# A new order of work in the seam between two passes, two banks for relative products, and convolution passes without a loop

### What does this kernel compute?

```python
def helper(x, i):
    x = x + _swin(_ln(x, ln1g[i], ln1b[i]), Wqkv[i], Wout[i], bout[i], Wrel[i], rcb[i], rpb[i], pos)
    h = _ln(x, ln2g[i], ln2b[i]) @ W1[i].T + b1[i]
    h = jax.nn.relu(_dwconv(h, Wdw[i], bdw[i]))
    return x + h @ W2[i].T + b2[i]

def _swin(x, Wqkv, Wout, bout, Wrel, rcb, rpb, pos):
    ...
    content = jnp.einsum('bhwtd,bhwsd->bhwts', q + rcb[None, :, None, None, :], k) * DKEY ** (-0.5)
    rel_logits = jnp.einsum('bhwtd,hpd->bhwtp', q + rpb[None, :, None, None, :], rel_k)
    attn = jax.nn.softmax(content + _rel_shift(rel_logits), axis=-1)
    out = jnp.einsum('bhwts,bhwsd->bhwtd', attn, v)
    ...
```

### What was edited?

In `BETWEEN` the last values jobs and the feed-forward jobs alternate (V4 H4 V5 H5 V6 H6 V7 H7); R0 to R3 stand between the jobs Q4 to Q7 and behind them, no longer among the F jobs; B0 to B3 stand behind X2. Relative products 0 to 4 use banks 6 and 7 in turn, the others bank 0. `USUM_AT` goes from 12 to 17, and the load of the residual then waits for GpSimd's sums and not for TensorE's. Waits are moved accordingly. The loops over the convolution passes become straight code on TensorE, ScalarE, VectorE and GpSimd.

```diff
...
 
 
 END_KINDS = "OANXHMYFB"
-BETWEEN = jobs("T0 O0 O1 T1 A0 O2 O3 T2 T3 A1 N0 A2 A3 Q0 Q1 X0 Q2 N1 Q3 X1 N2 N3 X2 P0 P1 V0 H0 P2 X3 V1 H1 "
-               "P3 H2 V2 V3 H3 P4 V4 V5 H4 V6 V7 H5 M0 M1 H6 H7 Q4 Q5 Y0 Y1 Q6 M2 Q7 R0 M3 Y2 B0 B1 B2 B3 "
-               "p0 F0 R1 p1 Y3 F1 R2 p2 F2 R3 p3 F3 R4")
+BETWEEN = jobs("T0 O0 O1 T1 A0 O2 O3 T2 T3 A1 N0 A2 A3 Q0 Q1 X0 Q2 N1 Q3 X1 N2 N3 X2 B0 B1 B2 B3 P0 P1 V0 H0 P2 X3 V1 "
+               "H1 P3 H2 V2 V3 H3 P4 V4 H4 V5 H5 V6 H6 V7 H7 M0 M1 Q4 R0 Q5 Y0 R1 Q6 Y1 M2 R2 Q7 M3 Y2 R3 "
+               "p0 F0 p1 Y3 F1 p2 F2 R4 p3 F3")
 END = [j for j in BETWEEN if j[0] in END_KINDS]
 START = jobs("n0 n1 n2 n3") + [j for j in BETWEEN if j[0] not in END_KINDS]
 
...
 REL_AT = {5: 0, 6: 1, 7: 2, 8: 4, 9: 5, 10: 6, 11: 6, 12: 8, 13: 9, 14: 10, 15: 10}
 V_DVE = 6
 PARTS_AT = 0
+RELS_IN_SEAM = 5
 PARTS_DONE = 4
 STATS_AT = 6
 USTATS_AT = 2
 UNORM_AT = 7
-USUM_AT = 12
+USUM_AT = 17
 TABLES_AT = 5
 TABLES_REL = 1 + max(m for m, at in REL_AT.items() if at < TABLES_AT)
 NORM_AT = 13
...
                 elif c == 0:
                     pe.wait_ge(xT_taken.sem, xT_taken.at(it, b + 1))
                 if k == NB:
+                    pe.wait_ge(v_act.sem, v_act.at(it, 6))
+                    pe.wait_ge(v_dve.sem, v_dve.of(it, lt, V_DVE))
+                if k == NB + 1:
                     pe.wait_ge(v_act.sem, v_act.at(it, NW // 4))
-                    pe.wait_ge(v_dve.sem, v_dve.of(it, lt, V_DVE))
                 if k >= 2:
                     pe.wait_ge(q_taken.sem, q_taken.of(it, lt, k - 1))
                 nc.tensor.matmul(ps[2 * (k % 2)][:, :], wqc if lt is None else wq[c], xT[:, blk(b)], start=True, stop=True).then_inc(q_ready.sem, 1)
...
                                             start=True, stop=True, skip_group_check=True)
                 last.then_inc(v_ready.sem, 1)
             if job == "R":
-                if k == 0:
-                    pe.wait_ge(q_taken.sem, q_taken.of(it, lt, CH * NB - 1))
-                if k == 1:
+                if k == 0 and after:
+                    pe.wait_ge(h_taken.sem, h_taken.at(lt - 1, CH * NB))
+                pe_rel(pe, it, lt, k)
+                if k == 4:
                     pe.wait_ge(q_taken.sem, q_taken.of(it, lt, CH * NB))
                     pe.wait_ge(k_taken.sem, k_taken.of(it, lt, CH * NB))
-                pe_rel(pe, it, lt, k)
 
         def pe_outputs(pe, c, b, bank):
 
...
                                                 start=False, stop=c == CH - 1, skip_group_check=True)
                 last.then_inc(f_ready.sem, 1)
 
+        def rel_bank(n):
+            return ps[6 + n % 2 if n < RELS_IN_SEAM else 0]
+
         def pe_rel(pe, it, lt, n):
 
             hp, tb = divmod(n, NB)
...
                 pe.wait_ge(q1_dve.sem, q1_dve.at(lt, 2 * (hp // 2 + 1)))
                 pe.wait_ge(q2_copied.sem, q2_copied.at(lt, 32 * (hp // 2 + 1)))
                 pe.wait_ge(q3_placed.sem, q3_placed.at(lt, 2 * (hp // 2 + 1)))
-            if n >= 1:
+            if n > RELS_IN_SEAM:
                 pe.wait_ge(rel_taken.sem, rel_taken.at(lt, n))
+            elif 2 <= n < RELS_IN_SEAM:
+                pe.wait_ge(rel_taken.sem, rel_taken.at(lt, n - 1))
             for j in range(TB):
                 t = tb * TB + j
-                dst = ps[0][:, j * NW:(j + 1) * NW]
+                dst = rel_bank(n)[:, j * NW:(j + 1) * NW]
                 for i, (r, q) in enumerate(((RA, QA), (RB, QA), (RC, QC))):
                     last = nc.tensor.matmul(dst, r[:, hp, 2 * (WIN - 1 - t):2 * (2 * WIN - 1 - t)], q[:, hp // 2, hp % 2, t, :],
                                             start=i == 0, stop=i == 2, skip_group_check=True)
...
                 for m in rels[:1]:
                     pe_rel(pe, it, lt, m)
                 if n == USUM_AT and p:
-                    pe.wait_ge(rel_taken.sem, rel_taken.at(lt, NSTEP))
+                    pe.wait_ge(oT_taken.sem, oT_taken.of(it, lt, NB))
                     pe_usum(pe, p - 1)
                 if n < NSTEP and lt is None:
                     pe_conv_scores(pe, it, n)
...
                     if n == 3 and lt is None:
                         pe.wait_ge(x2_ready.sem, x2_ready.at(it, 0))
                     if n == 3 and lt is not None:
+                        pe.wait_ge(rel_taken.sem, rel_taken.at(lt, RELS_IN_SEAM))
                         pe.wait_ge(v_act.sem, v_act.at(it, NW // 4))
                         pe.wait_ge(v_dve.sem, v_dve.of(it, lt, V_DVE))
                     pe_values(pe, it, lt, n - 3)
...
                     b = n - NORM_AT
                     if b == 0:
                         pe.wait_ge(rel_taken.sem, rel_taken.at(lt, NSTEP))
-                        if p:
-                            pe.wait_ge(usum_taken.sem, usum_taken.at(p - 1, 2))
                     if b >= 1:
                         pe.wait_ge(oT_taken.sem, oT_taken.of(it, lt, b))
                     pe_outputs(pe, 0, b, ps[0])
...
                         pe_start(pe, it + 1, None, job, k, True)
 
             if pairs > 1:
-                with pe.Fori(0, pairs - 1) as b0:
+                for b0 in range(pairs - 1):
                     conv(b0, CONV_BETWEEN)
             conv(pairs - 1, CONV_END)
             if layers:
...
             hp, tb = divmod(n, NB)
             act.wait_ge(rel_ready.sem, rel_ready.at(lt, n + 1))
             nc.scalar.activation(relT[hp % 2][:, :, tb * TB:(tb + 1) * TB],
-                                 ps[0][:, :].rearrange("p (t w) -> p w t", w=NW), ACT.Copy)\
+                                 rel_bank(n)[:, :].rearrange("p (t w) -> p w t", w=NW), ACT.Copy)\
                 .then_inc(rel_taken.sem, 1)
 
         def act_outputs(act, it, lt, c, b, bank, v_bias):
...
             if job == "B" and p is not None:
                 if k == 0:
                     dve.wait_ge(tt_in.sem, tt_in.at(p, 32))
+                dve.wait_ge(xn2_ready.sem, xn2_ready.at(it, k + 1))
                 part = tt[:, k * TPB:(k + 1) * TPB, :].rearrange("p n c -> p (n c)")
                 nc.vector.tensor_tensor(xb, xb, part, ALU.add).then_inc(tt_added.sem, 1)
             if job == "M":
...
                     if p:
                         sp.wait_ge(u_ready.sem, u_ready.at(p - 1, NB))
                         store_xr(u_scr, p - 1, stored_u)
-                        sp.wait_ge(usum_ready.sem, usum_ready.at(p - 1, 2))
+                        sp.wait_ge(u_added.sem, u_added.at(p - 1, 2))
                         sp.wait_ge(stored_u, p * 32)
                     else:
                         sp.wait_ge(stored_a, pairs * 32 + lt * 96)
...
```

More of the change, by code:

```diff
@@ L966, in _ @@
             if pairs > 1:
-                with act.Fori(0, pairs - 1) as b0:
+                for b0 in range(pairs - 1):
                     conv(b0, CONV_BETWEEN)
@@ L1351, in _ @@
             if pairs > 1:
-                with dve.Fori(0, pairs - 1) as b0:
+                for b0 in range(pairs - 1):
                     made = conv(b0, Own(dve, dve_own, OWN_ROW + OWN_GN + b0 * OWN0), CONV_BETWEEN)
@@ L1492, in _ @@
             if pairs > 1:
-                with pool.Fori(0, pairs - 1) as b0:
+                for b0 in range(pairs - 1):
                     conv(b0, Own(pool, pool_own, 1 + b0 * 5), CONV_BETWEEN)
```

### What did one profiled run look like?

How to read it: one execution, slowest core, us unless ns; L and a number is a source line. 1 busy time by engine, 2 the same in 40 slices (tenths; PEclk the granted TensorE clock), 3 DMA queues, 4 the chain that set the end, 5 groups by cost and what they waited for, 6 DMA issues and landing times. The chain is left out here.

```text
span 4731.2 us, 167210 instructions
## 1 busy us (share of the span) xinstructions
PE 4307.5 (91%) x69348; PEld 3454.2 (73%) x69348; DVE 3680.9 (78%) x8729; ACT 2187.4 (46%) x3902; POOL 1050.4 (22%) x1269
## 2 busy tenths in 40 slices
PE   7999799999998999999989999999998998999687
PEld 5777577777776777777777777777777777777465
DVE  6888778777777877777777877777878888887556
ACT  3334345545544545554444545454444444444333
POOL 4444211111111111111111111111112222222455
PEclk9999799999999999999989999999999999999899
DMA  2222211111121111111211111112121222222253
GB/s 68 71 71 66 53 47 49 51 48 51 47 54 42 51 48 51 48 48 47 54 42 47 49 50 52 48 47 54 42 55 53 58 64 64 64 60 69 65 145 94
DMA packets 401316, 271.03 MB, mean 57 GB/s; under 512 B 20381, under 2 KB 382613, under 8 KB 400629
## 3 DMA queue, kind: packets, MB, share of 16 engines
q1 hardware_dynamic: 380149, 194.00, 14.6%
q10 hardware_dynamic: 20480, 67.13, 5.7%
HBM read 125.01 MB, written 68.94 MB: 41 GB/s over the span
## 5 line engine op out<-in xcount | busy, mean ns | idle before, releaser
L1157 DVE TENSOR_REDUCE mx<-ps 128x8 f32<-128x512 f32 x640 | 439.3, 686 | 426.8 <-PE ps L604 379.3
L552 PE MATMUL ps<-QA,RA 128*128 128x32 bf16 x8192 | 675.0, 177 | 41.4 <-ACT kE L853 25.9
L552 PEld LDWEIGHTS ps<-QA,RA 128*128 128x128 bf16 x8192 | 628.1, 96 | 93.9 <-issue 54.4
L552 PE MATMUL ps<-QC,RC 128*128 128x32 bf16 x8192 | 669.6, 176 | 3.1 <-issue 2.9
L552 PE MATMUL ps<-QA,RB 128*128 128x32 bf16 x8192 | 669.5, 176 | 3.1 <-issue 3.0
L1413 POOL TENSOR_SCALAR rstd<-mv 128x4 f32<-128x4 f32 x320 | 85.1, 266 | 2503.6 <-DVE mv L1043 2311.8
L552 PEld LDWEIGHTS ps<-QA,RB 128*128 128x128 bf16 x8192 | 628.8, 96 | 3.7 <-issue 2.0
L552 PEld LDWEIGHTS ps<-QC,RC 128*128 128x128 bf16 x8192 | 626.7, 96 | 4.5 <-issue 4.4
L927 ACT ACTIVATE PT<-ps 128x512 f32<-128x512 f32 x640 | 381.3, 596 | 490.8 <-PE ps L616 490.8
L629 PE MATMUL ps<-Vd,PT 128*64 128x66 f32 (+1 forms) x10240 | 445.1, 231 | 23.0 <-DVE osb L1174 22.1
L1161 DVE TENSOR_TENSOR S<-ps,mx 128x512 f32<-128x512 f32 x640 | 442.6, 692 | 21.9
(11 more groups left out here) (179 smaller groups left out, 9336.1 us busy)
## 6 DMA issues: line engine op xcount, KB each, us to landing
xs<-a_scr SPq DMA_DIRECT2D x64, 512.0 KB, 4.2
xr<-a_scr SPq DMA_DIRECT2D x64, 512.0 KB, 4.3
a_scr<-xr SPq DMA_DIRECT2D x48, 512.0 KB, 3.3
t_scr<-xr SPq DMA_DIRECT2D x32, 512.0 KB, 4.0
QC<-QA ACTq DMA_DIRECT2D x64, 256.0 KB, 3.8
QA<-QA ACTq DMA_DIRECT2D x64, 256.0 KB, 3.4
QC<-kE ACTq DMA_DIRECT2D x64, 256.0 KB, 3.8
QA<-kE ACTq DMA_DIRECT2D x64, 256.0 KB, 3.7
```

The source lines that it names most:

```text
L552: last = nc.tensor.matmul(dst, r[:, hp, 2 * (WIN - 1 - t):2 * (2 * WIN - 1 - t)], q[:, hp // 2, hp % 2, t, :], start=i == 0, stop=i == 2, ...
L1157: own.made(nc.vector.tensor_reduce(mx[:, n % 2, :], bank, AX_X, ALU.max))
```

### How fast was the old version?

| | |
|---|---|
| time, median of 3 runs | 4722.15 us (4719.59 to 4722.88) |
| profiled execution | 4733.1 us, span 4731.2 us |
| TensorE matmuls busy | 4307.5 us, 91% |
| VectorE busy | 3680.9 us, 78% |
| ScalarE busy | 2187.4 us, 46% |
| GpSimd busy | 1050.4 us, 22% |
| mean granted TensorE clock | 0.961 |

### What was predicted before the run?

The layers' 32 passes take most time, and TensorE loses its time in the seams between them. 87 us from seams and about 25 from token sums, convolution nothing, sum to 112 us: 4612 us predicted, 4575 to 4690 in 8 of 10 cases.

### What happened to the run time?

Change in run time: -2.7%.

The changed kernel takes 4589.15 us in the median (4584.70 to 4604.46, 4 runs), the kernel before 4722.47 us beside it: a ratio of 0.9725, 95% interval 0.9702 to 0.9748. The profiled span went from 4731.2 to 4602.8 us, by 128.4 us.

What follows compares the result with a forecast made beforehand.

Steps and rivals of the forecast that it cites:

- The wait of 2.3 us and the slow products behind it, some 4 us a seam: Seam between passes: TensorE idles 2.32 us for ScalarE ahead of a feed-forward product; three slowed steps add about 1.8 us.
- About 1 us of idle stays for VectorE's last copy of values: Seam after the reorder: the next product waits for VectorE's last copy of values, so about 1 us of idle stays.
- 2.8 us a seam, 87 us over 31 seams: Seams between layer passes: of about 5 us lost, 2.8 us a seam is won, as VectorE is nearly full there.
- Early relative products fill the ends of ScalarE's and VectorE's chains: Seam: four relative products in two banks between the query products fill the chains' ends; the 0.9 us wait goes.
- 25 us from the token sums: Last layer: moving the token sums five steps later gives about 25 of the 30.3 us TensorE waits for GpSimd.
- Added tokens ahead of the values keep VectorE's work the same: Last layer: moving the added tokens ahead of the values leaves VectorE's work unchanged; no gain counted.
- Convolution passes written out: nothing: Convolution stage: straight code in place of loops counted as nothing, as no wait seems to belong to a loop's edge.
- The strongest other way, feed-forward outputs standing bare behind VectorE's query parts: Seam's tail keeps one relative product, not four; relative evictions delay the last query; 1.5 us lost a seam, 4770 us; slower 0.09.

### Why was the prediction right, and where a step of it failed?

The forecast was 4612 us, in a range of 4575 to 4690; 4589 us was measured. The gain was 133 us where the forecast's sum had 112 (that sum, taken from 4722 us, gives 4610 us and not 4612).

The main cause of the measured outcome is the order of values and feed-forward blocks together with the split of the wait behind it. With the old order put back into the changed kernel, and nothing else, it costs 82.2 us (4671.32 us; 71 us against the kernel before timed beside it). Put into the kernel before alone, with the split wait, the new order brings 64.1 us (4663.54 us), and at the end of the third layer this kernel stands at 3349.7 us, where the fully changed one stands at 3350.4 and the kernel before at 3421.8. The second cause is the last layer's token sums: put back at step 12 alone, with the waits they had, they cost 34.0 us (4623.19 us; 23 us against the kernel before timed beside it). The rest of the gain is in the last layer too: it took 974.2 us before, 974.6 with the new order alone, 941.9 with everything but the later token sums, and 914.5 in the changed kernel. With the old order put back into the changed kernel the last layer takes 932.7 us, so the order is worth 18 us there once the rest is in place, which is about what it costs more to take out than it brings alone. The 33 us between 974.6 and 941.9 have no run of their own.

*The wait of 2.3 us and the slow products behind it, some 4 us a seam.* Right. ScalarE evicted two values blocks (L866) and a feed-forward block (L943) in one heap before the seventh feed-forward block, and two more products behind the wait (L445) were slow; in the seam of the kernel before at 1500 us:

```profile
1497.23 3.15 ACT L866 ACTIVATE Vd<-ps 64x256 f32<-64x256 f32 x8
1500.40 1.27 ACT L943 ACTIVATE work<-ps,col 128x512 f32<-128x512 f32 x2
1502.10 1.45 PE L445 MATMUL ps<-xT,w_att 128*128 128x512 f32 x2
1505.05 1.49 PE L445 MATMUL ps<-xT,w_att 128*128 128x512 f32 x2
```

TensorE stood still for 2.32 us, and the granted clock of the six microseconds around its going on was 0.72, in 22 of 24 seams. Alternating leaves 0.87 us in most seams, 1.2 us at most, and a clock of 1.00 in all 24. The Trainium skill says of the clock (TensorE: Matmul & The Clock Gate, Part 1) that it passes either half or all of the pulses of the full clock; the trace agrees, with the same pair of products at 1.91 us behind the wait and at 1.02 us later, and 0.72 as the mean of a stretch with both.

*About 1 us of idle stays for VectorE's last copy of values.* Right: 0.87 us in most seams.

*2.8 us a seam, 87 us over 31 seams.* A little small for an ordinary pass of the first three layers, which went from 115.79 to 112.62 us, 3.2 us. But where a new layer begins the gain is less steady: the two passes at the first border took 248.9 us before and 248.2 after, as TensorE then waits for the new layer's weights (10.4 us of idle ahead of the table product in three borders, 4.8 us before). This comes with the early relative products: it is 4.1 us with four of them put back among the feed-forward outputs, and 10.3 us with the old order of values and feed-forward blocks put back instead. The forecast had no such term.

*Early relative products fill the ends of ScalarE's and VectorE's chains.* This step failed. Four relative products were put back among the feed-forward outputs, and the kernel took 4584.39 us, no more than with them early. The step took a place in the order for the cause. Of that part of the change only the bank showed a gain: the first relative product used to share bank 0 with a query product and waited for its eviction, 25.9 us before and 34.2 us with the new order alone; in a bank that no query product uses the wait is gone, early or late, with one such bank or two (4593.08 us with one). In an ordinary pass the bank gives 0.8 us: 113.08 us with the new order alone in bank 0, 112.25 with the two banks and the relative products in their old place; apart from the waits that go with the banks nothing else differs between these two in the first three layers. The early place takes about 0.4 us of that back (112.62), and more at the borders. The Trainium skill (PSUM — Partial Sum Buffer, Summary: rules for kernel authors) puts it as a rule: where PSUM is read while matmuls run, let them target a different bank; these runs agree, as the 25.9 us of waiting went with the bank.

*25 us from the token sums.* The size is about right, in part by luck: with the sums put back at step 12 the kernel took 34.0 us more, or 23 us against the kernel before timed beside it, and 27.4 us in the traces of the last layer. The sum counted the wait alone (5.0 us a pass) and left out the attention step behind it at the lower clock, some 1.7 us more (4.0 us for a step that takes 2.3 at the full clock); the forecast had counted just that for the other wait.

*Added tokens ahead of the values keep VectorE's work the same.* VectorE's work stayed about the same, but the step still seems to have failed, as it took the same work for the same time. The additions stood between VectorE's convolution steps and its query parts, and ScalarE's first relative eviction had to wait for them. With the new order of values and feed-forward blocks alone, a pass of the last layer takes 125.75 us, against 125.5 before: a relative product waits longer there for that eviction, 17.4 us over the layer where it was 9.2, and that ate much of the gain. With everything but the later token sums it takes 121.65 us. Neither the early relative products nor the second bank makes that difference: with either undone the last layer takes some 916 us, as against 914.5. The early additions are the one part of the change left that belongs to the last layer alone; they were not run alone, so the 4 us are argued and not shown, and the move out of bank 0 may have a part in them.

*Convolution passes written out: nothing.* So it is, as far as the traces show: VectorE's last addition of the stage ended at 514.7 us before and at 512.8 us in the changed kernel, and in four more kernels without the loop at 512.1 to 515.8 us.

*The strongest other way, feed-forward outputs standing bare behind VectorE's query parts.* It did not come: with three more products among the outputs again the time was within 5 us of the changed kernel's (4584.39 us), and an ordinary pass was no longer (112.25 against 112.62 us).

### What carries over to other kernels?

When several engines walk one list of jobs, look for a heap in it: evictions in a row on one engine can become a wait on the engine that feeds it, though there is time enough for both on average. After the order is changed, look at every wait that was written for the old one, and let each product wait only for the bank that it writes itself; here that split was worth 45 of 64 us. A product moved ahead also needs its inputs earlier: here TensorE came to wait for weights at three borders, 10 us in all. Price a wait of TensorE with the products behind it, not by its idle time alone.

### What did the runs show of the hardware?

How short a pause can go with a slow TensorE was not foreseen, nor that the length of the pause alone does not settle it. In the first three layers of the kernel before, behind 2.3 us of idle ahead of the seventh feed-forward block, the clock of the six microseconds around its end was 0.72 in 22 of 24 seams. With the old order put back into the changed kernel the same pause, at the same place, 2.3 us in 20 seams and 2.6 us in four, came with a slow clock in 16 of 24. With 1.9 us ahead of the fifth query product (2.1 us in three seams) it did so in 13 of 24, and with 0.87 us (1.2 us at most) in none.
